# Attention layers: the terms of the exponents that need only the base are made ahead of the wait for the spread logits

**Profile.** One profiled execution on the slowest core, in us unless ns is written; L12 is line 12 of the kernel. 1 busy time (PEld: TensorE's weight loads), 2 busy tenths in 40 slices (PEclk: granted clock), 3 DMA queues, 4 the chain that ended last, 5 costly groups with the idle time before them and its releaser, 6 DMA issues. The chain is left out here.

```text
span 4100.8 us, 77112 instructions
## 1 busy us (share of the span) xinstructions
PE 3756.8 (92%) x20508; PEld 3133.7 (76%) x20508; DVE 2520.2 (61%) x7400; ACT 2113.2 (52%) x5215; POOL 1188.9 (29%) x1524
## 2 busy tenths in 40 slices
PE   3699999999849999999999699999996999999997
PEld 1599999999739999999999666666664677777775
DVE  9644454445475555555555477777774767777675
ACT  0466666666424444444454366666662444444442
POOL 0333330000132222222222233333332444444442
PEclk9899999999869999999999899999997999999998
DMA  1133332323312222222222233333334333333331
GB/s 63 57 106 116 114 116 106 116 113 116 114 46 86 85 85 86 86 85 86 86 86 85 87 99 101 102 102 102 100 97 134 103 113 108 127 102 115 110 103 39
DMA packets 224349, 398.12 MB, mean 97 GB/s; under 512 B 32794, under 2 KB 114842, under 8 KB 224314
## 3 DMA queue, kind: packets, MB, share of 16 engines
q1 hardware_dynamic: 177306, 271.66, 19.6%
q10 hardware_dynamic: 25184, 84.56, 5.2%
q0 software_dynamic: 21824, 41.50, 3.4%
HBM read 253.23 MB, written 167.66 MB: 103 GB/s over the span
## 5 line engine op out<-in xcount | busy, mean ns | idle before, releaser
L1257 PE MATMUL ps_h<-w_next,features_t_parts 128*128 128x346 f32 (+2 forms) x7680 | 1545.6, 347 | 0.0
L1257 PEld LDWEIGHTS ps_h<-w_next,features_t_parts 128*128 128x128 f32 x7680 | 1238.2, 189 | 109.8 <-issue 53.0
L1008 POOL TENSOR_TENSOR features_t_parts<-features_t,features_t_parts 128x512 fp32r<-128x512 f32 x160 | 203.2, 1270 | 1103.1 <-ACT features_t_parts L1073 1103.1
L1066 ACT ACTIVATE features_t<-ps_t,bias_c 128x128 f32<-128x128 f32 x1296 | 370.6, 369 | 281.6 <-PE ps_t L1251 274.8
L707 PE MATMUL ps_h<-w,x_norm_t 128*128 128x346 f32 x2844 | 466.2, 321 | 1.6 <-DVE x_norm_t L628 1.6
L707 PEld LDWEIGHTS ps_h<-w,x_norm_t 128*128 128x128 f32 x2844 | 457.8, 189 | 8.4 <-issue 1.9
L1052 ACT ACTIVATE weights_steep<-ps_b,exponent_shifts 128x64 f32<-128x64 f32 x656 | 215.6, 329 | 460.8 <-DVE exponents L1158 460.8
L1145 DVE TENSOR_REDUCE edge_max<-ps_b 128x4 f32<-128x256 f32 x164 | 69.7, 425 | 462.1 <-PE ps_b L1227 462.1
L1183 DVE SCALAR_TENSOR_TENSOR state<-state,base_scale,ps_a 128x256 f32<-128x256 f32 x648 | 267.4, 474 | 2.5 <-PE ps_a L1243 2.4
L1902 PE MATMUL ps_rot<-g_xn_t,wq 128*128 128x512 f32 x960 | 251.0, 413 | 11.9 <-DMA g_xn_t<-x_norm_t_parts 11.9
L628 DVE TENSOR_TENSOR x_norm_t<-ps_h,x_norm_t 128x512 fp32r<-128x512 f32 x79 | 54.7, 692 | 307.7 <-ACT x_norm_t L559 307.7
(11 more groups left out here) (354 smaller groups left out, 6355.2 us busy)
## 6 DMA issues: line engine op xcount, KB each, us to landing
state<-h_table SPq DMA_DIRECT2D x166, 520.0 KB, 3.5
h_table<-next_rows SPq DMA_DIRECT2D x80, 520.0 KB, 2.7
h_table<-h_rows ACTq DMA_DIRECT2D x79, 520.0 KB, 2.7
g_xn_t<-x_norm_t_parts SPq DMA_DIRECT2D x80, 512.0 KB, 5.7
x_norm_t_parts<-x_norm_t ACTq DMA_DIRECT2D x79, 512.0 KB, 3.4
gnn_out<-next_rows SPq DMA_DIRECT2D x80, 256.0 KB, 2.0
x_rows<-in_x_dram SPq DMA_DIRECT2D x78, 256.0 KB, 2.6
g_x_sum<-in_x_dram SPq DMA_DIRECT2D x39, 512.0 KB, 3.8
```

The costliest lines, as they stand in the source:

```text
L1008: e.tensor_tensor(ft[:, p, 1, D:HC], ff[:, 1, :], ft[:, p, 0, D:HC].bitcast(f32), ALU.subtract).then_inc(S["second_ready"], 1)
L1066: last = e.activation(ff[:, j, b * P:(b + 1) * P], pst[:, b * P:(b + 1) * P], ACT.Relu, bias=bcol[:, 4 * j + b:4 * j + b + 1])
L1257: last = e.matmul(out, ft[:, p, a, k * P:(k + 1) * P], w[:, b, k, c0:c1], start=(k == 0 and n == 0), stop=(k == KH - 1 and n == 2))
```

**Starting point.**

| what | of the kernel before |
| --- | --- |
| time, median of 3 (lowest, highest) | 4101.18 us (4099.27, 4102.04) |
| the profiled execution | 4102.41 us, span 4100.8 us, mean granted TensorE clock 0.967 |
| busy over the span | PE 92%, DVE 61%, ACT 52%, POOL 29% |
| first attention layer, 1500 to 1600 us | PE 100.00 us busy, DVE 53.15 us |
| second attention layer, 2500 to 2600 us | PE 95.07 us busy, DVE 77.36 us |
| PE's waits for the combined rows, 2500 to 2900 us | 19.4 us in 43 waits, longest 0.5 us |
| PE's waits for them, 1400 to 2200 us | none |
| L1145 maximum of an item, 128x4 from 128x256 in ps_b | mean 0.425 us, 164 of them |
| one of the small 128x4 operations, L1150 to L1158 | 0.15 to 0.17 us, next dependent one starts 0.19 to 0.20 us after its start |
| state (base rows) from issue to landing, around 2500 us | 3.4 to 3.6 us |

**Computes.**

```python
def gat_conv(x, src, dst, W, a_src, a_dst, bias):
    n = x.shape[0]
    h = (x @ W).reshape(n, H, C)
    al_s = jnp.einsum('nhc,hc->nh', h, a_src)
    al_d = jnp.einsum('nhc,hc->nh', h, a_dst)
    e = jax.nn.leaky_relu(al_s[src] + al_d[dst], NEG_SLOPE)   # NEG_SLOPE = 0.2
    emax = jax.ops.segment_max(e, dst, num_segments=n)
    w = jnp.exp(e - emax[dst])
    denom = jax.ops.segment_sum(w, dst, num_segments=n)
    alpha = w / denom[dst]
    out = jax.ops.segment_sum(h[src] * alpha[:, :, None], dst, num_segments=n)
    return out.reshape(n, H * C) + bias
...
h = jax.nn.relu(gat_conv(x, src, dst, W1, a_src1, a_dst1, b1))
h = jax.nn.relu(gat_conv(h, src, dst, W2, a_src2, a_dst2, b2))
return h @ Wfc + bfc
```

**Change tried.** The copy of the base's destination logits, their multiple by 0.2, and the old maximum's sum with its leaky relu move into a function that is called ahead of the wait for the spread logits (`a_done`); the wait for the base rows (`loaded`) moves with them. What stays behind the maximum works on 4 columns. The copy and each of the two steps of the old maximum are now waited for.

```diff
--- before.py
+++ after.py
@@ -1137,22 +1137,26 @@
             e.wait_ge(S["first_hi"], i + 1)
             e.tensor_tensor(ft[:, p, 1, 0:D], ff[:, 0, :], ft[:, p, 0, 0:D].bitcast(f32), ALU.subtract).then_inc(S["first_ready"], 1)
 
+        def base_exponents(i, it, p, o):
+
+            new = state[:, 2 + p, :]
+            e.wait_ge(loaded[p], it * 16 + 16)
+            bm, ba = (flat[:, bass.ds(o + k, HEADS)] for k in (ALS, ALD))
+            c.link(e.tensor_copy(new[:, ALD:HALF], ba))
+            c.mark(e.tensor_scalar(shift[:, HEADS:2 * HEADS], new[:, ALD:HALF], 0.2, None, ALU.mult))
+            c.link(e.tensor_tensor(z2[:, HEADS:2 * HEADS], bm, new[:, ALD:HALF], ALU.add))
+            c.link(e.scalar_tensor_tensor(z2[:, HEADS:2 * HEADS], z2[:, HEADS:2 * HEADS], 0.2, z2[:, HEADS:2 * HEADS], ALU.mult, ALU.max))
+
         def softmax_exponents(i, it, p, o):
             new = state[:, 2 + p, :]
+            base_exponents(i, it, p, o)
             e.wait_ge(S["a_done"], i + 2)
 
             spread = psb[:, 0:SH].rearrange("p (h s) -> p h s", h=HEADS)
             c.link(e.tensor_reduce(mx[:, :], spread, axis=AX.X, op=ALU.max))
-            e.wait_ge(loaded[p], it * 16 + 16)
-            bm, ba = (flat[:, bass.ds(o + k, HEADS)] for k in (ALS, ALD))
-            c.mark(e.tensor_copy(new[:, ALD:HALF], ba))
-
-            c.link(e.tensor_tensor(new[:, ALS:ALD], mx[:, :], bm, ALU.max))
-            c.mark(e.tensor_tensor(z2[:, HEADS:2 * HEADS], bm, new[:, ALD:HALF], ALU.add))
-            c.mark(e.tensor_tensor(z2[:, 0:HEADS], new[:, ALS:ALD], new[:, ALD:HALF], ALU.add))
-            c.sync()
-            c.mark(e.tensor_scalar(shift[:, HEADS:2 * HEADS], new[:, ALD:HALF], 0.2, None, ALU.mult))
-            c.link(e.scalar_tensor_tensor(z2[:, :], z2[:, :], 0.2, z2[:, :], ALU.mult, ALU.max))
+            c.link(e.tensor_tensor(new[:, ALS:ALD], mx[:, :], flat[:, bass.ds(o + ALS, HEADS)], ALU.max))
+            c.link(e.tensor_tensor(z2[:, 0:HEADS], new[:, ALS:ALD], new[:, ALD:HALF], ALU.add))
+            c.link(e.scalar_tensor_tensor(z2[:, 0:HEADS], z2[:, 0:HEADS], 0.2, z2[:, 0:HEADS], ALU.mult, ALU.max))
             e.tensor_tensor(shift[:, 0:HEADS], new[:, ALD:HALF], z2[:, 0:HEADS], ALU.subtract).then_inc(S["e_ready"], 1)
             e.tensor_tensor(shift[:, HEADS:2 * HEADS], shift[:, HEADS:2 * HEADS], z2[:, 0:HEADS], ALU.subtract).then_inc(S["e_ready"], 1)
             e.tensor_tensor(ee[:, :], z2[:, HEADS:2 * HEADS], z2[:, 0:HEADS], ALU.subtract).then_inc(S["e_ready"], 1)
```

**Estimate beforehand.** VectorE's exponents' chain was taken to set the pace in the second attention layer. A net loss of about 0.6 us a pair, likeliest about 28 us over 40 pairs, gave 4129 us, range 4090 to 4162.

**Effect.** Slower: a run takes 0.9% more time than it did.

| | kernel before | changed kernel |
| --- | --- | --- |
| median (lowest to highest) | 4100.23 us (4098.12 to 4102.12, 6 runs) | 4136.92 us (4133.86 to 4141.62, 6 runs) |
| ratio, 95% interval | | 1.009 [1.0077, 1.0103] |
| span of the profiled execution | 4100.8 us | 4132.2 us |
| mean granted TensorE clock | 0.967 | 0.969 |
| start of the last L1008 (end of the second attention loop) | 3079.0 us | 3112.6 us |

The change made the kernel 36.7 us slower by the medians, 31.4 us by the two profiled spans. All of it lies in the second attention layer: its first L1008 starts at 2355.6 us before and at 2355.1 us after, its last one 33.6 us later, and TensorE's waits for VectorE's combine (L1187, the former L1183) grew by 34.5 us.

A forecast was written before the change was run, and what follows sets the result against it.

The forecast's parts named there:

- What bounds the kernel there: First attention layer: TensorE busy all 100 us, nothing to win; second: idle 5 us of 100, about 0.45 us an item.
- The idle time was no room: Second layer, ahead of the maximum: VectorE's sequencer loads base offsets, so four added operations, about 0.65 us, fit only with one load.
- GpSimd holds them: Second layer, item with two loads: early operations are caught behind GpSimd's subtraction until 2614.14, exposing the maximum (0.42 us).
- The size: Second layer: a pair of items loses about 0.6 us net, up to 1.4; over 40 pairs 24 to 56, likeliest about 28.
- the gain of the other: Second layer, item with one load: the four operations just fit before GpSimd, and the item gains about 0.2 us.
- The first term: Second layer, item with two loads: the shifts end 0.7 to 1.0 us later than before.
- the 0.2 us by which the list behind the maximum was to be shorter: Second layer, chain behind the maximum: a copy, a sum and a multiple leave it, worth about 0.2 us an item.
- another case: Second layer: the last operation of the other item is caught too, and a pair loses up to 1.4 us.
- The rivals: Second layer: the longer operation list with its semaphore steps, or the earlier base-row wait, costs the time; no chances given.
- The other way: Second layer: moved operations precede GpSimd or aren't held, 0.2 us an item over 80 items, 4085 us; faster by over 0.2%: 0.19.

**Why the prediction was right, and where a size was off.**

The main cause, outright: while GpSimd's subtraction of 128x512 runs (1.27 us), it holds VectorE's copy of 4 columns, and the change put this copy ahead of the maximum over the spread logits, at the moment when GpSimd starts. In every second item of the second attention layer VectorE's copy of 4 columns then took 1.25 us (0.17 when nothing holds it), and the maximum (0.42 us), which had run beside GpSimd, came after it, behind three more small operations. With that copy alone moved ahead, the kernel took 4136.15 us, as the whole change did (4136.92), against 4100.4 before.

- **What bounds the kernel there.** I said that the first attention layer can win nothing, and that in the second TensorE's idle time ends with VectorE's combine, which adds an item's result to the base rows. Right: TensorE stayed busy for 100.00 of 100 us in the first, and its waits for the combined rows in the two attention layers grew from 37.7 to 72.2 us, which is the loss.
- **The idle time was no room.** The profile puts VectorE's idle time ahead of the maximum down to TensorE. I read it as the time in which VectorE's sequencer loads base offsets into registers, two in one item of each pair and one in the other, so that with two loads the early operations would meet GpSimd. Right: in the changed kernel the sequencer was through with two loads at 2604.6 us, 0.9 us after VectorE had run dry (2603.66) and just ahead of GpSimd's start (2604.76). In the item with one load the early operations began 0.67 us ahead of GpSimd and none was held. With one of the two loads moved behind the early operations, all else of the change kept, the time fell by 43 us to 4093.87 us, 0.9985 of the kernel before [0.9975, 0.9995].
- **GpSimd holds them.** I took that from a copy of 4 columns that lasted 0.73 us and ended as GpSimd did. Right: with the subtraction cut to 8 columns (0.20 us) the copy took 0.18 us in the changed kernel, and 0.17 us in the kernel before. The operations that were seen held are the copy (1.25 us) and the maximum of two SBUF tensors that merges the new maxima with the old ones (0.65 us instead of 0.16, and 1.11 us with the copy alone moved); the maximum over PSUM kept its 0.42 us beside GpSimd. The Trainium skill, page "SBUF — State Buffer", section "Who interferes with whom", says that VectorE and GpSimd share one pair of ports under an exclusive lock, that VectorE needs it for a copy in a two-port mode and, against a GpSimd operation that reads SBUF, for an operation with two SBUF inputs, and that a reduce never contends on this chip. By that rule, the traces agree for the operation with two inputs and for the reduce, and for the copy if it ran in a two-port mode, which no run here shows.
- **The size.** I put the loss of the item with two loads, caught behind GpSimd, at 0.7 to 1.0 us and the gain of the other at about 0.2, hence 24 us in 40 pairs as the low end and 28 as the likeliest (which is 0.7 us a pair, while the text said about 0.6). The first term was too small: the shifts came 1.12 us later (3.05 us after GpSimd's start instead of 1.93). Counted from GpSimd's end, the three early operations behind the copy took 0.67 us, the maximum with its step 0.46, and the rest up to the shifts 0.66; before, the shifts started 0.66 us after GpSimd's end. So the 0.2 us by which the list behind the maximum was to be shorter doesn't show in this item. The gain of the other item was right, 0.22 us (1.71 instead of 1.93). Together that is 0.90 us a pair, 36 us in 40 pairs; the starts of GpSimd's subtractions give 0.86 and 34 us; measured 36.7 us by the medians.
- **Luck in the range.** The time of 4136.92 us lay 8 us above the forecast of 4129 and inside the range of 4090 to 4162. But with my largest loss for the caught item (1.0 less 0.2 us, 40 times) the sum ends at 4133. The room above that came from another case, in which the last early operation of the other item is caught too, and that didn't happen: it began 0.11 us ahead of GpSimd and took its 0.16 us.
- **The rivals.** The list of operations being longer, and its semaphore steps, isn't the cause here: the copy alone brings the loss. It has a cost of its own where nothing hides it: with GpSimd's subtraction cut to 8 columns in both kernels, nothing was held and the changed order was still 22.7 us slower (4076.95 against 4054.21). I had expected 0 to 12 us. The earlier wait for the base rows isn't the cause either: moved ahead alone it gave 4098.22 us, 0.9993 [0.9983, 1.0002].
- **The other way.** Faster was possible if nothing was caught, at 4085 us by my sum. With nothing caught the kernel came to 4093.87 us, since the moved load, not GpSimd, then held up the maximum in one item of each pair: it came 1.01 us after the last early operation's start, where it comes 0.28 us after it without a load between.

**What to carry to other kernels.**

Before moving small VectorE work into idle time ahead of a wait, ask what the idle time really is (register loads leave VectorE idle under another engine's name), and what GpSimd does at that moment. An operation that GpSimd holds belongs behind one that it doesn't hold. With the maximum over PSUM first, beside GpSimd, and the small SBUF operations after it, only the small ones wait, and the maximum's 0.42 us cost nothing; the other way round its time comes on top of GpSimd's. And a GpSimd elementwise operation on a loop's critical path is worth a look by itself: cutting this one from 512 columns to 8, which leaves part of the result out, gave 46 us, more than the order of 4-column operations did. Whether moving or splitting it would give some of that was not tried.

**What the runs showed of the hardware that I had not expected.**

- The whole loss can hang on 0.1 to 0.2 us: the early operations that ended 0.05 us after GpSimd's start (the last began 0.11 us ahead of it) gained 0.22 us, those that began 0.04 us behind it lost 1.12 us (their shifts against GpSimd's start).
- A register load between two VectorE operations showed as 0.84 and 0.87 us of idle VectorE, put down to the operation before it, although the load itself is recorded with 0.30 us; its register arithmetic and check belong to it.
- Some 4-column operations took 0.21 to 0.24 us instead of 0.16 in the half of the loop with two loads, where they ran at the time at which GpSimd issues its gather (1.09 us long from 2607.04 us in the changed kernel, while an operation at 2607.34 took 0.23). No run tells whether it is that.
- The part behind the attention layers took 6.6 us longer in the kernel in which only a base-offset load had moved behind the maximum, which doesn't touch that part, at a granted clock of 0.93 instead of 0.96 in its last 200 us window: changes of some 5 us in the total of this kernel can't be put down to the edited place without the stage's own end.
